# Preparing each stage in the stage ahead of it, and moving one round of weight planes

## The chip, the cores and the metric

One core of a Trainium2 chip runs the whole program. The metric is the device time of one execution in microseconds; the median of three runs stands for a kernel.

Five engines work from queues of their own: TensorE (PE), VectorE (DVE), ScalarE (ACT), GpSimd (POOL) and SyncE (SP, which here only issues DMAs and waits for them). Each engine takes its queue in order; between engines the order is set by semaphores, written out by hand.

## The reference, cut to what matters

The input is X, 1024 tokens of 512 features (4 sequences of 256). Six residual steps follow, each on a layer norm of X (no weight, no bias):

```python
x = x + 0.5 * ffn0(layernorm(x))     # one 512x512 matrix with a LoRA update, and a bias
x = x + attention0(layernorm(x))     # 32 heads, low-rank q and kv, keys picked by an indexer
x = x + 0.5 * ffn0(layernorm(x))     # the same weights again
x = x + 0.5 * ffn1(layernorm(x))     # SwiGLU, 512 -> 1376 -> 512, weights quantised to NF4 and back
x = x + attention1(layernorm(x))     # 32 heads, 8 kv heads, 16 cached blocks of 32 keys ahead
x = x + 0.5 * ffn1(layernorm(x))
```

In attention0 an indexer of 16 heads gives each query a score for each key, and only the 128 best keys under the causal mask are attended. In ffn1 the three matrices are rounded, in blocks of 64, to the nearest of 16 NF4 codes times the block's largest magnitude. All is float32; the kernel splits each float32 operand into a high and a low part and takes three matmuls for one product.

## The kernel before, in words

X stays in SBUF as 8 tiles of 128 tokens. The stages follow each other as blocks: `setup`, `ffn0` (called f0), `latents`, `indexer`, `attention0`, a `recycle` that frees the semaphores, `ffn0` again (f1), `ffn1` (g0), `attention1`, `ffn1` (g1), `store`. A block ends when the queues of all its engines have ended, so the slowest queue of a stage holds the next stage.

**Norms** (class `Norm`, L125 to L220). Every stage with a norm works through the same steps: `sums` on DVE per tile (L159), `variance` (L165, L167), a root on ACT (`scalar_std`, L204), `refine` on DVE (L225 to L233; reciprocal and one Newton step on 128x8 values), `rows` on DVE per tile (L177, writes z), a turn on PE (L219), the high part on ACT (L209) and the low part on DVE (L199). A stage's sums are mostly taken in the stage ahead as its tiles become final; variance, root, refine and the first rows stand at the start of the stage itself. f0 and f1 take all eight sums at their own start.

**setup and f0.** `setup` (L236) loads the LoRA factors, w0 and X, forms the update on PE (L287), adds it to w0 on DVE (L281) and stores the sum to DRAM (L257). f0 and f1 load it back (L554), split it on ACT (L587) and POOL (L562), and do a turn and a product for each tile. In f0, SP also runs the `gather`: it reads the list of chosen cache blocks (L1801) and, for each of 16, copies the block's keys and values from DRAM to DRAM (L1806); it waits for them all before its queue ends.

**latents** (L831) loads its projection and four tables on SP (L868 and after), splits the projection on ACT (L910) and POOL (L877), and projects each tile.

**Planes.** The rounding to NF4 is done by 15 comparisons (planes) per part; a round is three parts, 45 planes. A part is loaded by ACT's queue; `prepare` on DVE (L467 to L474) and `pool_scale` on POOL (L480) bring it to its block's scale; ACT (L429, Sign) or DVE (L491) makes each plane; PE adds it up with two matmuls (L523, L524); DVE scales the sum (L499), PE turns it (L533), ACT copies it (L436) and stores it (L441). The 11 rounds lie beside other work: one in each four heads of the indexer, one in each of the groups 1 to 7 of attention0.

**indexer** (L1050). Per head: PE makes the query product (12 matmuls) and the scores (12), ACT splits q (L1171), the head's weights (L1166) and takes the relu (L1176), DVE subtracts (L1216) and adds the scores (L1222), POOL subtracts (L1095). At its end POOL's `affine_select` (L1118) writes the scores from which TopK picks.

**attention0** (L1248), 8 groups of 4 heads. Group 0 (`first`) carries no planes: DVE runs TopK (16 rounds, L1009 to L1024) while the group's eight query parts are rotated: ACT copies the product (L1588) and its swapped form (L1582), POOL multiplies and adds (L1356, L1363, L1366), ACT takes the high part (L1577), POOL the low part (L1350). In the other groups DVE takes over the swapped form. Then, for each group, a fill part and eight units: scores with the mask added on PE (L1435), exponentials on ACT (L1622), normalising on POOL (L1400), turns on PE (L1451), products with v. The output projection of a group is done in the next group; that of the last one is left for the end.

**store** (L2440) writes X back with one DMA of 2 MB.

Of the kernel before, what the change touches and what calls it, by code (L numbers as in the profile page):

```python
# [71 lines left out]
NF_BESIDE = IDX_H // 4  # L72
# [66 lines left out]
class Norm:  # L139
# [4 lines left out]
    def __init__(self, c, ctx, name, banks=(0, 1), later=None):  # L144
# [3 lines left out]
        sem = lambda n: c.sem(f"{name}_{n}")  # L148
# [4 lines left out]
        sb = lambda n, s, d=F32: ctx.enter_context(nc.sbuf_tensor(f"{name}_{n}", s, d))  # L153
        self.stats, self.mv = sb("stats", [P, TT, 6]), sb("mv", [P, TT, 2])
        self.tmp = sb("tmp", [P, 5, TT])
        self.z = c.z
# [23 lines left out]
    def vector(self, dve, after=lambda t: None, summed=False):  # L180

        if not summed:
            for t in range(TT):
                self.sums(dve, t)
        self.variance(dve, 0, TT)
        self.refine(dve, 0, TT)
        for t in range(TT):
            self.rows(dve, t)
            if t:
                self.low(dve, t - 1)  # L190
                after(t - 1)
        self.low(dve, TT - 1)
        after(TT - 1)
# [12 lines left out]
    def scalar_hi(self, act, t):  # L206
# [3 lines left out]
                               ACT.Copy).then_inc(self.hi_done, 1)  # L210

# [25 lines left out]
def setup(c):  # L237

    nc = c.nc
    with ExitStack() as ctx:  # L240
        sb = lambda n, s, d=F32: ctx.enter_context(nc.sbuf_tensor(n, s, d))
        w_raw, la, lb, lw = sb("w_raw", [P, KT, D]), sb("lora_a", [P, D]), sb("lora_b", [P, D]), sb("lora_w", [P, 1])
        loaded, ident_made, scaled, merged = c.sem("su_loaded"), c.sem("su_ident"), c.sem("su_scaled"), c.sem("su_mm")
        summed, kept = c.sem("su_summed"), c.sem("su_kept")
        x_loaded = c.sem("su_x")
        with nc.Block() as block:

            @block.sync
            def _(sp):
                sp.dma_start(la[:, :], c.ins["lora_a"]).then_inc(loaded, 16)  # L250
                sp.dma_start(lb[:, :], c.ins["lora_b"]).then_inc(loaded, 16)
                sp.dma_start(lw[:, :], c.ins["lora_w"].unsqueeze(1).broadcast_to([LORA_N, LORA_R]).unsqueeze(2)
                             ).then_inc(loaded, 16)
                sp.dma_start(w_raw[:, :, :], c.ins["w0"].rearrange("(k p) n -> p k n", p=P)).then_inc(loaded, 16)
                sp.dma_start(c.X[:, :, :], c.ins["x"].rearrange("(t p) n -> p t n", p=P)).then_inc(x_loaded, 16)
                sp.wait_ge(summed, KT)
                sp.dma_start(c.w0.rearrange("(k p) n -> p k n", p=P), w_raw[:, :, :]).then_inc(kept, 16)  # L257
                sp.wait_ge(kept, 16)
                sp.wait_ge(x_loaded, 16)

            @block.gpsimd
            def _(pool):
# [6 lines left out]
                c.dequant.pool_tables(pool)  # L269

            @block.vector
            def _(dve):
                dve.wait_ge(ident_made, 2)
                c.dequant.vector_tables(dve)
                dve.wait_ge(loaded, 64)
# [263 lines left out]
def ffn0(c, name, following, beside=None):  # L539

    nc = c.nc
    with ExitStack() as ctx:
        norm = Norm(c, ctx, name)
        product, biased, added = c.sem(f"{name}_product"), c.sem(f"{name}_biased"), c.sem(f"{name}_added")
        sb = lambda n, s, d=F32: ctx.enter_context(nc.sbuf_tensor(f"{name}_{n}", s, d))
        w, wh, wl, bias = (sb("w", [P, KT, D]), sb("wh", [P, KT, D], F32R), sb("wl", [P, KT, D], F32R),
                           sb("bias", [P, D]))
        w_loaded, bias_loaded, w_hi, w_lo = (c.sem(f"{name}_{n}") for n in ("w_loaded", "bias_loaded", "w_hi", "w_lo"))
        job = beside(c, ctx) if beside else None
        with nc.Block() as block:  # L550

            @block.sync
            def _(sp):
                sp.dma_start(w[:, :, :], c.w0.rearrange("(k p) n -> p k n", p=P)).then_inc(w_loaded, 16)  # L554
                sp.dma_start(bias[:, :], c.ins["bias"].partition_broadcast(P)).then_inc(bias_loaded, 16)
                if job:
                    job(sp)
# [7 lines left out]
            def _(pe):  # L565
# [10 lines left out]
                for t in range(TT):  # L576
                    norm.turn(pe, t)
                    if t == 1:
                        pe.wait_ge(w_lo, 1)
# [2012 lines left out]
```

## Time and profile before

| | |
|---|---|
| median of 3 runs | 2606.31 us (2603.94 to 2606.52) |
| profiled execution | 2605.33 us, span 2603.4 us |
| mean granted clock of TensorE | 0.961 |
| PE busy | 2366.1 us, 91%, 13466 matmuls |
| DVE, ACT, POOL busy | 1538.1 us (59%), 1197.5 us (46%), 862.4 us (33%) |

The share of busy time is a mean over stages that differ. The page's second part shows them: it cuts the span into 40 slices of 65 us, and each digit is a tenth of a slice.

```profile
PE   5589779898989996999899999999999999997998
PEclk8689889999999997999999999999999999998999
```

The first slice holds setup and f0, the second latents; the third to the fifth are mostly the indexer, and the fifth and sixth hold attention0's group 0.

### The profile page before, as it was taken

The page shows a single profiled execution, that of the slowest core. Times are in us where ns is not written, and L with a number is a line of the kernel's source. Part 1 is how long each engine was busy: PE and PEld are TensorE (multiplying, and loading weights), DVE is VectorE, ACT ScalarE, POOL GpSimd, SP SyncE. Part 2 cuts the span into 40 slices and gives each one's busy share as a digit, 9 for nine tenths or more (in the row PEclk, how much of TensorE's full clock was granted, in tenths as well). Part 3 has the DMA queues.
Part 4 walks back from the last instruction along what each step waited for, and adds up shares of the span by engine and source line. Part 5 has one row for each costly group of instructions (what it writes and reads, how often), then busy time and mean ns, then how long its engine had stood idle before and what let it go on. Part 6 is the DMA issues. An engine that isn't in the chain of part 4 may idle for free. (4 is left out here: it accounts for less than half of the span.)

```text
span 2603.4 us, 38334 instructions
## 1 busy us (share of the span) xinstructions
PE 2366.1 (91%) x13466; PEld 1956.4 (75%) x13466; DVE 1538.1 (59%) x2986; ACT 1197.5 (46%) x2509; POOL 862.4 (33%) x982
## 2 busy tenths in 40 slices
PE   5589779898989996999899999999999999997998
PEld 3456556676666764887788898989898888986886
DVE  6566777666766666433566666666656566666421
ACT  1344356556665652322554454545454545543311
POOL 0022265443544430003252535353443525221000
PEclk8689889999999997999999999999999999998999
DMA  4023001101111001300001010101001010002200
GB/s 155 22 74 102 30 33 53 49 17 57 50 50 52 21 21 63 91 26 33 17 9 41 9 41 9 41 9 38 13 1 42 9 41 9 9 10 73 61 1 33
DMA packets 64045, 98.66 MB, mean 38 GB/s; under 512 B 6778, under 2 KB 35194, under 8 KB 62330
## 3 DMA queue, kind: packets, MB, share of 16 engines
q1 hardware_dynamic: 54074, 78.50, 9.2%
q10 hardware_dynamic: 9792, 17.83, 2.2%
q8 instruction: 106, 1.74, 0.3%
q14 instruction: 73, 0.60, 0.1%
HBM read 84.51 MB, written 15.99 MB: 39 GB/s over the span
## 5 line engine op out<-in xcount | busy, mean ns | idle before, releaser
L2076 POOL TENSOR_SCALAR a_prob<-a_prob,a_rec 128x768 f32<-128x768 f32 x256 | 233.5, 912 | 587.0 <-DVE a_rec L2345 586.9
L2240 ACT ACTIVATE a_ph<-psum 128x768 fp32r<-128x768 f32 x256 | 208.0, 813 | 429.5 <-PE psum L2117 429.5
L2350 DVE TENSOR_TENSOR a_pl<-psum,a_ph 128x768 fp32r<-128x768 f32 x256 | 244.9, 957 | 116.4 <-ACT a_ph L2240 116.1
L2339 DVE TENSOR_REDUCE a_nmax<-psum 128x1 f32<-128x768 f32 x256 | 244.3, 954 | 54.6 <-PE psum L87 53.5
L87 PE MATMUL psum<-a_ph,a_vh 128*128 128x256 f32 x768 | 234.7, 306 | 10.4 <-DVE a_ol L2356 9.3
L2233 ACT ACTIVATE a_prob<-psum,a_nmax 128x768 f32<-128x768 f32 x256 | 229.9, 898 | 17.6 <-DVE a_nmax L2339 16.4
L87 PE MATMUL psum<-a_pl,a_vh 128*128 128x256 f32 x768 | 216.7, 282 | 0.0
L87 PE MATMUL psum<-a_ph,a_vl 128*128 128x256 f32 x768 | 216.7, 282 | 0.0
L2117 PE MATMUL psum<-ident,a_prob 128*128 128x128 f32 x1536 | 211.2, 274 | 5.4 <-DVE a_pl L2350 2.8
L2117 PEld LDWEIGHTS psum<-ident,a_prob 128*128 128x128 f32 x1536 | 178.6, 140 | 23.1 <-issue 10.3
L87 PE MATMUL psum<-a_kh,a_qh 128*128 128x384 f32 x512 | 173.5, 339 | 1.4 <-DVE a_ql L2364 1.4
L87 PE MATMUL psum<-a_kh,a_ql 128*128 128x384 f32 x512 | 172.7, 337 | 0.0
L87 PE MATMUL psum<-a_kl,a_qh 128*128 128x384 f32 x512 | 171.9, 336 | 0.0
L1875 POOL TENSOR_TENSOR a_rot<-a_raw,a_tables 128x320 f32<-128x320 f32 x128 | 111.9, 900 | 173.2 <-DMA a_raw<-in_group 173.0
L87 PE MATMUL psum<-a_woh,a_oh 128*128 128x512 f32 x384 | 156.2, 407 | 10.1 <-DVE a_ql L2364 10.1
L429 ACT ACTIVATE dq_plane_a<-dq_v,dq_sides 128x512 f16<-128x512 f32 x235 | 158.6, 718 | 8.1 <-ACT dq_turned L436 4.3
L1400 POOL TENSOR_SCALAR a_prob<-a_prob,a_rec 128x128 f32<-128x128 f32 (+1 forms) x256 | 107.2, 440 | 165.1 <-DVE a_rec L1757 164.8
L87 PEld LDWEIGHTS psum<-a_ph,a_vh 128*128 128x128 f32 x768 | 145.6, 190 | 18.5 <-issue 14.2
L87 PE MATMUL psum<-a_wol,a_oh 128*128 128x512 f32 x384 | 152.8, 398 | 0.0
L87 PE MATMUL psum<-a_woh,a_ol 128*128 128x512 f32 x384 | 152.7, 398 | 0.0
L2371 DVE TENSOR_TENSOR X<-psum,X 128x512 f32<-128x512 f32 x128 | 88.5, 692 | 105.7 <-PE psum L87 105.0
L87 PEld LDWEIGHTS psum<-a_pl,a_vh 128*128 128x128 f32 x768 | 146.6, 191 | 1.5
(295 smaller groups left out, 6420.8 us busy)
## 6 DMA issues: line engine op xcount, KB each, us to landing
a_raw<-in_group SPq DMA_DIRECT2D x8, 2048.0 KB, 8.5
a_raw<-in_group SPq DMA_DIRECT2D x8, 1536.0 KB, 7.5
g_wl<-dequantised SPq DMA_DIRECT2D x22, 512.0 KB, 3.5
dq_v<-in_nf ACTq DMA_DIRECT2D x35, 256.0 KB, 2.7
dequantised<-dq_turned ACTq DMA_DIRECT2D x33, 256.0 KB, 2.1
a_raw_o<-in_wo SPq DMA_DIRECT2D x16, 512.0 KB, 3.7
ix_raw<-in_idx_wq SPq DMA_DIRECT2D x16, 256.0 KB, 2.7
g_wl<-dequantised SPq DMA_DIRECT2D x44, 48.0 KB, 2.3
```

The lines of the kernel that those rows point to most:

```text
L87: last = pe.matmul(out, w, x, start=start and i == 0, stop=stop and i == n - 1)
L429: dq.c.nc.scalar.activation(dq.plane_a[:, self.a_slot(k), :], dq.v[:, p, :], ACT.Sign, bias=dq.sides[:, s:s + 1], scale=dq.side[s][0]).the ...
L1400: nc.gpsimd.tensor_scalar(x, x, rec[:, u % 2, 2 * h + t:2 * h + t + 1], 1.0, ALU.mult, ALU.mult).then_inc(normed, 1)
L1875: nc.gpsimd.tensor_tensor(rot[:, i, :, :], x[:, :, :, side], table, ALU.mult).then_inc(self.rot_part, 1)
L2076: nc.gpsimd.tensor_scalar(prob[:, v % 2, :], prob[:, v % 2, :], rec[:, v % 2:v % 2 + 1], 1.0, ALU.mult, ALU.mult).then_inc(normed, 1)
L2117: last = pe.transpose(c.psum[:, 4 + k // 3, (k % 3) * P:(k % 3 + 1) * P], prob[:, v % 2, k * P:(k + 1) * P], c.ident[:, :])
L2233: nc.scalar.activation(prob[:, s, :].rearrange("p (a n) -> p a n", a=2), c.psum[:, 2 * s:2 * s + 2, 0:HK], ACT.Exp, bias=nmax[:, s:s + 1], ...
L2240: nc.scalar.activation(key_tiles(ph[:, (v // 2) % 2, :, (v % 2) * P:(v % 2 + 1) * P]), turned_banks, ACT.Copy).then_inc(pt_hi, 1)
L2339: nc.vector.tensor_reduce(nmax[:, s:s + 1], c.psum[:, 2 * s:2 * s + 2, 0:HK], mybir.AxisListType.XY, ALU.max, negate=True).then_inc(maxed, 1)
L2350: nc.vector.tensor_tensor(key_tiles(pl[:, m, :, cols]), turned_banks, f32(key_tiles(ph[:, m, :, cols])), ALU.subtract).then_inc(pt_lo, 1)
L2371: nc.vector.tensor_tensor(c.X[:, t, :], bank, c.X[:, t, :], ALU.add).then_inc(work_read, 1)
```

## The change

Five parts. (1) The indexer's first four heads run without planes; its other twelve heads carry three rounds instead of four. attention0 carries a round in each of its eight groups, group 0 too; there ACT makes planes 0 to 13 between the query parts, DVE plane 14 inside TopK, and the rest follow as in the other groups. A second part of that round is prepared at the indexer's end. (2) `Norm.begin` takes refine for the first four tiles and the first two rows; each stage calls it, with sums, variance and root, at the end of the stage ahead. The stage itself begins with the variance of tiles 4 to 7 and refines them at t = 4. The kernel has one z for all stages; f1's semaphores are set anew behind `recycle` (`resume`). (3) `setup` takes over f0's norm and splits w0 straight from SBUF; X is loaded in four pieces. The store of w0 to DRAM moves into f0's SP queue, and at attention0's end w0 is loaded and split for f1. (4) latents' loads move into f0's SP queue ahead of the gather, its split into f0 (ACT at t = 2, and POOL); f1's SP queue sends the first three chunks of g0. (5) The block `store` goes; g1 stores each tile as it is added.

```diff
-NF_BESIDE = IDX_H // 4
+NF_BESIDE = IDX_H // 4 - 1
...
+    def begin(self, dve):
+
+        self.refine(dve, 0, self.HALF)
+        self.rows(dve, 0)
+        self.rows(dve, 1)
 
...
-    def vector(self, dve, after=lambda t: None, summed=False):
-
-        if not summed:
-            for t in range(TT):
-                self.sums(dve, t)
-        self.variance(dve, 0, TT)
-        self.refine(dve, 0, TT)
+    def vector(self, dve, after=lambda t: None):
+
+        self.variance(dve, self.HALF, TT)
         for t in range(TT):
-            self.rows(dve, t)
+            if t == self.HALF:
+                self.refine(dve, self.HALF, TT)
+            if t >= 2:
+                self.rows(dve, t)
             if t:
                 self.low(dve, t - 1)
                 after(t - 1)
...
-                sp.dma_start(la[:, :], c.ins["lora_a"]).then_inc(loaded, 16)
-                sp.dma_start(lb[:, :], c.ins["lora_b"]).then_inc(loaded, 16)
+                def two(i):
+                    sp.dma_start(c.X[:, 2 * i:2 * i + 2, :], c.ins["x"].rearrange("(t p) n -> p t n", p=P)
+                                 [:, 2 * i:2 * i + 2, :]).then_inc(x_loaded[i], 16)
+
+                sp.dma_start(la[:, :], c.ins["lora_a"]).then_inc(lora, 16)
+                sp.dma_start(lb[:, :], c.ins["lora_b"]).then_inc(lora, 16)
                 sp.dma_start(lw[:, :], c.ins["lora_w"].unsqueeze(1).broadcast_to([LORA_N, LORA_R]).unsqueeze(2)
-                             ).then_inc(loaded, 16)
-                sp.dma_start(w_raw[:, :, :], c.ins["w0"].rearrange("(k p) n -> p k n", p=P)).then_inc(loaded, 16)
-                sp.dma_start(c.X[:, :, :], c.ins["x"].rearrange("(t p) n -> p t n", p=P)).then_inc(x_loaded, 16)
-                sp.wait_ge(summed, KT)
-                sp.dma_start(c.w0.rearrange("(k p) n -> p k n", p=P), w_raw[:, :, :]).then_inc(kept, 16)
-                sp.wait_ge(kept, 16)
-                sp.wait_ge(x_loaded, 16)
+                             ).then_inc(lora, 16)
+                two(0)
+                sp.dma_start(w_raw[:, :, :], c.ins["w0"].rearrange("(k p) n -> p k n", p=P)).then_inc(w_loaded, 16)
+                for i in range(1, HALF):
+                    two(i)
...
+                for k in range(KT):
+                    pool.wait_ge(w_hi, k + 1)
+                    nc.gpsimd.tensor_tensor(wl[:, k, :], w_raw[:, k, :], f32(wh[:, k, :]), ALU.subtract).then_inc(w_lo, 1)
...
                 nc.vector.tensor_scalar(lb[:, :], lb[:, :], lw[:, 0:1], float(ALPHA) / LORA_R, ALU.mult, ALU.mult
                                         ).then_inc(scaled, 1)
+                sums(0)
+                sums(1)
                 for k in range(KT):
-                    dve.wait_ge(merged, k + 1)
-                    nc.vector.tensor_tensor(w_raw[:, k, :], c.bank(k), w_raw[:, k, :], ALU.add).then_inc(summed, 1)
+                    add(k)
+                    if k in (1, 2):
+                        sums(k + 1)
+                norm.variance(dve, 0, HALF)
+                norm.begin(dve)
+                for t in range(HALF, TT):
+                    sums(t)
+
+            @block.scalar
+            def _(act):
+                for k in range(KT):
+                    act.wait_ge(summed, k + 1)
+                    nc.scalar.activation(wh[:, k, :], w_raw[:, k, :], ACT.Copy).then_inc(w_hi, 1)
+                norm.scalar_std(act, 0, HALF)
...
-                sp.dma_start(w[:, :, :], c.w0.rearrange("(k p) n -> p k n", p=P)).then_inc(w_loaded, 16)
                 sp.dma_start(bias[:, :], c.ins["bias"].partition_broadcast(P)).then_inc(bias_loaded, 16)
-                if job:
-                    job(sp)
+                job.sync(sp)
 
             @block.gpsimd
             def _(pool):
-                pool.wait_ge(w_hi, 1)
-                nc.gpsimd.tensor_tensor(wl[:, :, :], w[:, :, :], f32(wh[:, :, :]), ALU.subtract).then_inc(w_lo, 1)
+                job.gpsimd(pool)
...
             def _(act):
-                act.wait_ge(w_loaded, 16)
-                nc.scalar.activation(wh[:, :, :], w[:, :, :], ACT.Copy).then_inc(w_hi, 1)
-                norm.scalar_std(act)
-                for t in range(TT):
-                    norm.scalar_hi(act, t)
+                norm.scalar(act, lambda t: job.scalar(act) if t == 2 else None)
+                following.scalar_std(act, 0, HALF)
...
                         sums(t - 3)
+                    if t - 3 == HALF - 1:
+                        following.variance(dve, 0, HALF)
...
                 norm.vector(dve, after)
                 sums(TT - 3)
                 add(TT - 2)
+                dve.wait_ge(norm.z_turned, TT)
+                following.begin(dve)
                 add(TT - 1)
                 sums(TT - 2)
                 sums(TT - 1)
...
+                else:
+                    rows = c.out.rearrange("(t p) n -> p t n", p=P)
+                    for t in range(TT):
+                        sp.wait_ge(added, t + 1)
+                        sp.dma_start(rows[:, t, :], c.X[:, t, :]).then_inc(stored, 16)
+                    sp.wait_ge(stored, TT * 16)
...
+    def sync(self, sp):
+        c = self.c
+        sp.dma_start(self.w[:, :, :], c.ins["proj"].rearrange("(k p) n -> p k n", p=P)).then_inc(self.loaded, 16)
+        sp.dma_start(c.w0.rearrange("(k p) n -> p k n", p=P), self.kept[:, :, :]).then_inc(self.stored, 16)
+        sp.dma_start(self.qw[:, :], c.ins["q_norm"].partition_broadcast(P)).then_inc(self.tables, 16)
+        sp.dma_start(self.kw[:, :], c.ins["kv_norm"].partition_broadcast(P)).then_inc(self.tables, 16)
+        sp.dma_start(self.cos[:, :, :], c.ins["key_cos"].rearrange("(h p) n -> p h n", p=P)).then_inc(self.tables, 16)
+        sp.dma_start(self.sin[:, :, :], c.ins["key_sin"].rearrange("(h p) n -> p h n", p=P)).then_inc(self.tables, 16)
+        self.gathering(sp)
+        sp.wait_ge(self.stored, 16)
+
+    def scalar(self, act):
+        act.wait_ge(self.loaded, 16)
+        for k in range(KT):
+            self.c.nc.scalar.activation(self.wh[:, k, :], self.w[:, k, :], ACT.Copy).then_inc(self.hi, 1)
+
+    def gpsimd(self, pool):
+        for k in range(KT):
+            pool.wait_ge(self.hi, k + 1)
+            self.c.nc.gpsimd.tensor_tensor(self.wl[:, k, :], self.w[:, k, :], f32(self.wh[:, k, :]), ALU.subtract
+                                           ).then_inc(self.lo, 1)
...
+    def sync(self, sp):
+        for n in range(self.SENT):
+            self.chunks.load(sp, n)
+
...
@@ -1111,9 +1203,12 @@
                 pool.wait_ge(masked, 1)
                 nc.gpsimd.affine_select(out=c.mask[:, :, 0:P], in_=c.mask[:, :, 0:P], compare_op=ALU.is_ge, fill=NEG,
                                         base=0, pattern=[[0, B], [-1, P]], channel_multiplier=1).then_inc(masked, 1)
+                for e in range(4):
+                    w_low(e + 2, e % 2)
                 with pool.Fori(0, NF_BESIDE - 1) as i:
                     four(i)
                 four(NF_BESIDE - 1, last=True)
+                beside.pool_scale(pool, NF_BESIDE, 1)
                 pool.wait_ge(summed, IDX_H * B + 2 * B)
                 nc.gpsimd.affine_select(out=work[:, :, :], in_=score[:, :, :], compare_op=ALU.is_ge, fill=NEG,
                                         base=P, pattern=[[0, B], [-1, S]], channel_multiplier=1).then_inc(base, 1)
...
                         if not (last and e == 3):
-                            head(i * 4 + (e + 1), 1 - e % 2)
+                            head(i * 4 + (e + 5), 1 - e % 2)
                         if e:
                             beside.tensor_turn(pe, i, e - 1)
                         beside.tensor_planes(pe, i, planes_at(2 * e))
-                        score_of(i * 4 + e, e % 2)
+                        score_of(i * 4 + (e + 4), e % 2)
 
                 beside.tensor_begin(pe)
                 head(0, 0)
+                for e in range(4):
+                    head(e + 1, 1 - e % 2)
+                    score_of(e, e % 2)
                 with pe.Fori(0, NF_BESIDE - 1) as i:
                     four(i)
                 four(NF_BESIDE - 1, last=True)
...
+                for e in range(4):
+                    q_high(e, e % 2)
+                    split_w(e + 2, e % 2, (e + 2) // 2)
+                    if e:
+                        relu_of(e - 1, 1 - e % 2)
+                with act.Fori(0, NF_BESIDE - 1) as i:
                     four(i)
                 four(NF_BESIDE - 1, last=True)
                 relu_of(IDX_H - 1, 1)
...
-                four(0, first=True)
-                with dve.Fori(1, NF_BESIDE) as i:
+                for e in range(4):
+                    q_low(e, e % 2)
+                    if e:
+                        adds(e - 1, 1 - e % 2)
+                with dve.Fori(0, NF_BESIDE) as i:
                     four(i)
                 adds(IDX_H - 1, 1)
-
-
-def attention0(c, topk, opening, spare):
+                beside.prepare(dve, NF_BESIDE, 1)
...
+                sp.wait_ge(absorbed, NG0 * 2 + 1)
+                sp.wait_ge(raw_read, NG0 * 2 + 1)
+                sp.wait_ge(w_part, NG0 * 2 + 1)
+                sp.dma_start(f32(wl1[:, :, :]), c.w0.rearrange("(k p) n -> p k n", p=P)).then_inc(joint_in, 16)
...
+                        if u == 0:
+                            beside.pool_scale(pool, g, 2)
+                    beside.pool_scale(pool, g + 1, 0)
+                    beside.pool_scale(pool, g + 1, 1)
 
                 groups(pool, group)
+                for k in range(KT):
+                    pool.wait_ge(joint_hi, k + 1)
+                    nc.gpsimd.tensor_tensor(wl1[:, k, :], f32(wl1[:, k, :]), f32(wh1[:, k, :]), ALU.subtract
+                                            ).then_inc(joint_lo, 1)
...
                         if k:
                             swapped(k - 1)
                             q_high(k - 1)
+                        else:
+                            beside.load(act, g, 2)
+                        beside.scalar_planes(act, g, product_planes(k) if k < 7 else fill_planes[:2])
...
                 groups(act, group)
-                beside.scalar_end(act, NF_BESIDE + NG0 - 1)
+                act.wait_ge(joint_in, 16)
+                for k in range(KT):
+                    nc.scalar.activation(wh1[:, k, :], f32(wl1[:, k, :]), ACT.Copy).then_inc(joint_hi, 1)
+                following.scalar_std(act, 0, TT // 2)
+                beside.scalar_end(act, NF_BESIDE + NG0)
...
-                        topk.vector(dve, lambda r: weights() if r == 1 else None)
+                        topk.vector(dve, lambda r: weights() if r == 1 else
+                                    beside.vector_planes(dve, g, range(14, 15)) if r == 12 else None)
...
-                        if not first:
-                            beside.vector_planes(dve, g - 1, product_planes(k))
-
-                    if not first:
-                        beside.vector_scale(dve, g - 1, 0)
+                        beside.vector_planes(dve, g, product_planes(k))
+
+                    beside.vector_scale(dve, g, 0)
                     if not first:
                         q_low(NQ - 1)
-                        beside.vector_planes(dve, g - 1, fill_planes)
+                    beside.vector_planes(dve, g, fill_planes)
...
                 groups(dve, group)
                 for t in range(TT):
                     add(NG0 - 1, t)
+                    dve.wait_ge(added, NG0 * TT - TT + t + 2)
+                    following.sums(dve, t)
+                    if t == TT // 2 - 1:
+                        following.variance(dve, 0, TT // 2)
+                    if t == TT - 3:
+                        following.begin(dve)
...
+                    if t == TT // 2:
+                        following.variance(dve, 0, TT // 2)
+                    if t == TT - 2:
+                        dve.wait_ge(norm.z_turned, TT)
+                        following.begin(dve)
                 sums(TT - 1)
```

## Rows read from the trace of the kernel before

**Rows 1.** Stretches: us from the start, length, each engine's busy time (instructions), clock, DMA

```profile
19.70:67.30 47.60, 28.77 (x128) 23.21 (x128) 32.68 (x62) 9.44 (x12) 4.50 (x1) 0.79 0.39 116
134.50:299.60 165.10, 153.10 (x792) 101.59 (x792) 105.95 (x265) 78.44 (x120) 36.69 (x32) 0.97 0.26 81
299.60:385.50 85.90, 60.58 (x294) 44.97 (x294) 69.60 (x239) 39.99 (x118) 51.53 (x71) 0.80 0.07 25
466.80:551.50 84.70, 76.61 (x439) 57.03 (x438) 56.53 (x121) 50.53 (x139) 38.06 (x51) 0.96 0.13 44
636.20:717.90 81.70, 73.64 (x438) 54.08 (x438) 55.94 (x121) 50.60 (x139) 38.01 (x51) 1.00 0.14 46
```

**Rows 2.** What PE waited for: us in total, times, longest

```profile
PE psum L219 <- DVE z L177: 72.4, 13, 18.9
...
PE psum L1435 <- DVE mask L1024: 4.6, 1, 4.6
```

**Rows 3.** Timeline of PE: start, length, line, operation, idle time before it and releaser

```profile
33.02 1.97 PE L219 MATMUL psum<-ident,z 128*128 128x128 f32 x8 [18.85 <-DVE z L177]
...
79.49 1.97 PE L219 MATMUL psum<-ident,z 128*128 128x128 f32 x8 [17.05 <-DVE z L177]
```

**Rows 4.** Timeline of SP: first and last pair of the gather, latents' first load

```profile
26.89 0.69 SPq L1806 DMA_DIRECT2D k_chosen<-in_k_cache  x1
...
64.30 0.53 SPq L1806 DMA_DIRECT2D v_chosen<-in_v_cache  x1
...
67.31 0.42 SPq L868 DMA_DIRECT2D lt_w<-in_proj  x1
```

**Rows 5.** Timeline of f0's start, POOL and DVE

```profile
27.26 4.50 POOL L562 TENSOR_TENSOR f_wl<-f_w,f_wh 128x2048 fp32r<-128x2048 f32 x1 [24.90 <-ACT f_wh L587]
...
28.97 2.81 DVE L227 TENSOR_TENSOR f_tmp<-f_tmp 128x8 f32<-128x8 f32 x1
```

**Rows 6.** Timeline of the indexer's first round: a prepare, a slot of planes

```profile
152.31 0.68 DVE L467 TENSOR_REDUCE dq_amax<-dq_v 128x8 f32<-128x512 f32 x1
...
153.19 0.39 PE L523 MATMUL psum<-dq_plane_d,dq_limbs 128*128 128x512 f16 x1
...
153.58 1.04 POOL L480 TENSOR_TENSOR dq_v<-dq_v,dq_inv 128x512 f32<-128x512 f32 x1 [5.32 <-DVE dq_inv L474]
...
156.04 0.58 PE L87 MATMUL psum<-ZH,ix_wh 128*128 128x512 f32 x1
```

**Rows 7.** Groups by line and shape in the stretch 184 to 222

```profile
L533 PE MATMUL psum<-ident,dq_scaled 128*128 128x128 f32 x12 | 1.8, 272 | 0.0
```

**Rows 8.** Timeline of group 0's query part: ACT and POOL

```profile
317.35 0.42 ACT L1577 ACTIVATE a_qh<-a_qf 128x256 fp32r<-128x256 f32 x1 [2.81 <-POOL a_qf L1366]
...
318.50 0.59 ACT L1582 ACTIVATE a_sw<-psum 64x512 f32<-64x512 f32 x1
...
319.43 1.27 POOL L1363 TENSOR_TENSOR a_sw<-a_sw,a_sinq 64x512 f32<-64x512 f32 x1
...
322.09 0.42 ACT L1577 ACTIVATE a_qh<-a_qf 128x256 fp32r<-128x256 f32 x1 [2.99 <-POOL a_qf L1366]
```

**Rows 9.** Timeline of groups 0 and 2: first turn of probabilities, planes on ACT

```profile
360.66 0.33 PE L1451 MATMUL psum<-ident,a_prob 128*128 128x128 f32 x1 [0.96 <-POOL a_prob L1400]
...
485.15 1.32 ACT L429 ACTIVATE dq_plane_a<-dq_v,dq_sides 128x512 f16<-128x512 f32 x2
...
516.14 0.33 PE L1451 MATMUL psum<-ident,a_prob 128*128 128x128 f32 x1 [0.29 <-POOL a_prob L1400]
```

**Rows 10.** Timeline of f1's start: sums and first turn

```profile
979.98 4.85 DVE L159 BATCH_NORM_STATS2 f_stats<-X 128x6 f32<-128x512 f32 x8 [1.56 <-PEq L2510]
...
993.49 1.97 PE L219 MATMUL psum<-ident,z 128*128 128x128 f32 x8 [15.80 <-DVE z L177]
```

**Rows 11.** What SP waited for at the end

```profile
SPq L2443 <- DMA out<-X: 6.7, 1, 6.7
```

**Rows 12.** Page, part 6: issues, KB each, median us to landing

```profile
dequantised<-dq_turned ACTq DMA_DIRECT2D x33, 256.0 KB, 2.1
```

More of the change, by code:

```diff
@@ L837, in latents, with __init__, beside, gpsimd @@
+class FirstChunks:
+    SENT = 3
+    def __init__(self, chunks):
+        self.chunks = chunks
+    def beside(self, ctx):
+        return self
+    def sync(self, sp):
+        for n in range(self.SENT):
+            self.chunks.load(sp, n)
+    def gpsimd(self, pool):
+        pass
+    def scalar(self, act):
+        pass
+def latents(c, norm, spare, projection):
     nc = c.nc
@@ L908, in _ @@
             def _(act):
-                act.wait_ge(w_loaded, 16)
-                nc.scalar.activation(wh[:, :, :], w[:, :, :], ACT.Copy).then_inc(w_hi, 1)
-                norm.scalar_std(act)
-                for t in range(TT):
-                    norm.scalar_hi(act, t)
-                    if t:
-                        sums(act, t - 1)
+                norm.scalar(act, lambda t: sums(act, t - 1) if t else None)
                 sums(act, TT - 1)
@@ L1232, in four @@
                         beside.vector_planes(dve, i, planes_at(2 * e))
-                        if not (first and e == 0):
-                            adds(n - 1, 1 - par)
+                        adds(i * 4 + (e + 3), 1 - par)
                         beside.vector_planes(dve, i, planes_at(2 * e + 1))
@@ L1522, in group @@
                             output(g - 1, EARLY + k)
-                        if not first and k:
-                            beside.tensor_planes(pe, g - 1, product_planes(k - 1))
+                        if k:
+                            beside.tensor_planes(pe, g, product_planes(k - 1))
                     if first:
@@ L1545, in group @@
                             scores(g, u + 2)
-                        if u in (3, 7) and not first:
-                            beside.tensor_turn(pe, g - 1, (u + 1) // 4)
+                        if u in (3, 7):
+                            beside.tensor_turn(pe, g, (u + 1) // 4)
                         turn(g, u)
@@ L1603, in group @@
                             q_high(k - 1)
-                        if not first:
-                            if k == 0:
-                                beside.load(act, g - 1, 2)
-                            beside.scalar_planes(act, g - 1, product_planes(k) if k < 7 else fill_planes[:2])
+                        if k == 0:
+                            beside.load(act, g, 2)
+                        beside.scalar_planes(act, g, product_planes(k) if k < 7 else fill_planes[:2])
                     q_high(NQ - 1)
@@ L1644, in group @@
                             o_high(u - 2)
-                        if u in (3, 7) and not first:
-                            beside.scalar_copy(act, g - 1, (u + 1) // 4)
+                        if u in (3, 7):
+                            beside.scalar_copy(act, g, (u + 1) // 4)
                         act.wait_ge(turned, n + 3)
@@ L1760, in group @@
                     maxes(1)
-                    if not first:
-                        beside.vector_planes(dve, g - 1, unit_planes(0))
+                    beside.vector_planes(dve, g, unit_planes(0))
                     recip(0)
@@ L1769, in group @@
                             o_low(u - 2)
-                        if u in (3, 7) and not first:
-                            beside.vector_scale(dve, g - 1, (u + 1) // 4)
+                        if u in (3, 7):
+                            beside.vector_scale(dve, g, (u + 1) // 4)
                         if u + 2 < NU:
@@ L2467, in macaron @@
         c.ident = sb(whole, "ident", [P, P])
+        c.z = sb(whole, "z", [P, 2, D])
+        f1 = Norm(c, whole, "f1")
         with ExitStack() as ctx:
+            joint = Region(c, ctx, 2 * KT * D, "joint")
+            split = lambda n: (joint.place(f"{n}_{x}", at, [P, KT, D], F32R) for x, at in (("wh", 0), ("wl", KT * D)))
+            w0h, w0l = split("f0")
+            w1h, w1l = split("f1")
             c.ident_bf = sb(ctx, "ident_bf", [P, P], BF16)
```

222 lines of the change are left out of this document (108 added, 114 removed).

## The prediction

> **What bounds the kernel now.** I read the page first: PE is busy for 91% of the span (the table above), so time can be won in two ways only: by taking matmuls out of stretches where PE is full, or by closing the stretches where it is empty. The table of stretches [rows 1] gives both kinds. An attention group with planes keeps PE at 73.6 to 76.6 us of 81.7 to 84.7; attention0's group 0 has 60.58 of 85.90, a hole of 25. The list of PE's waits then names the largest other hole: 72.4 us in 13 waits of a norm's first turns for the row tile z [rows 2]. PE's own timeline shows where: 18.85 us ahead of f0, 17.05 ahead of latents [rows 3], 15.80 ahead of f1 [rows 10]; the other ten share 20.7. Last, the SP queue during f0 [rows 4]: the gather's 32 copies start at 26.89 and 64.30, and latents' first load leaves at 67.31. With fifteen pitches between the first and the last pair, one pair takes 37.4/15 = about 2.5 us, whatever the engines do. So f0 has a floor that is SP's and not PE's.
>
> The profiled execution took 2605.33 us, 1.9 outside its span and 1.0 under the median shown. All terms below are against it.
>
> **Setup, f0 and the way to latents.** The moved norm, the split from SBUF and the X loads shorten what precedes f0's first turn, now at 33.02 [rows 3]. In setup DVE now also does the eight sums (4.85 us for eight [rows 10], half of them among the four adds), variance, refine and two z rows, and ACT a root. With those sums behind the last add, whose w0 comes a little later than before behind the first tiles of X, I get a setup that ends at 20.8 instead of 19.7 [rows 1], and f0's PE starts some 12 us earlier than 33.02. But that is no gain by itself. SP in f0 now issues the w0 store and five loads ahead of the gather. Their issues (about 0.45 us each, by the 0.42 of lt_w [rows 4]) make 2.7 to 3.4 us, and 2.2 MB goes into the queue ahead of the index load. Before, the first copy came 7.2 us after the block began (26.89 [rows 4] less 19.7); I take 10.4 now, 3.2 more, all issue time. From there 37.4 us to the last pair's second copy and 2.5 until it has landed: latents starts its first turn at about 20.8 + 10.4 + 37.4 + 2.5 + 0.6 = 71.7, where it was 79.49: **-7.8**. Bounds: the new loads cost the gather nothing (-11), or delay its index by 4 us more (-4). f0's PE work, 28.77 us [rows 1], starts at 21; with DVE's tail all of it has ended by about 54, so some 15 us of what was saved in front of f0 vanish under the gather. Inside latents the second half's refine moves into the loop at t = 4. It is a string of small operations on DVE, one of them the form of [rows 5]; at 0.2 us each for six, an estimate by the three that end a `prepare` between 152.99 and 153.58 [rows 6], it is 1.2 us; it may hide or not, I take **+0.6** (0 to 1.2).
>
> **Indexer.** Four heads lose 45 planes. In the trace one slot of seven planes runs from 153.19 to 156.04 on PE, which is full there [rows 6]: 0.407 each, 18.3 for 45. The twelve turns of a round are 1.8 us of work on PE [rows 7], in part overlapped: 18.3 to 20.1 so far. The first matmul behind a slot shows 0.58 us instead of the 0.39 of the plane's [rows 6]; eight such changes of kind a round give up to 1.5 more. I take **-20.2** (-18.3 to -21.6). A head without planes then is (38.0 - 20.2)/4 = 4.5 us on PE, by a round of 38.0 [rows 7]. Over the whole indexer ACT is busy 78.44 us and POOL 36.69 of 165.10, planes included, 4.9 and 2.3 a head, and DVE 105.95, 6.6 a head [rows 1]; two thirds of the 45 planes a round stand on DVE and a third on ACT, which leaves all three under 4.5. Nothing else becomes the limit.
>
> At the end one `prepare` and its `pool_scale` come between the last add of scores and the selection that TopK needs, and DVE and POOL have nothing beside them there: from 152.31 to the end of the scale at 154.62 is 2.31 us [rows 6], with a semaphore **+2.4** (1.0, the scale alone, if DVE finishes before the last adds; 2.5).
>
> **Group 0 takes 45 planes.** Its hole is not one idle stretch. For each of the eight query parts POOL is in a closed ring: ACT writes a_qh at 317.35, the swapped copy at 318.50 and the next a_qh at 322.09, 4.74 later, having waited 2.99 for POOL [rows 8]. The two new planes (1.32 us for two [rows 9]) stand in ACT's queue behind a_qh and ahead of the next copies. Their place matters: the swapped copy then ends at 319.09 + 1.3 = 320.4, whereas POOL began its sine product on it at 319.43 [rows 8]. I read +1.0 to +1.1 per ring, six or seven rings, three planes in the first: the query part gets 6.9 longer although ACT has 2.99 free in each. TopK on DVE, for whose mask PE waits 4.6 us [rows 2], covers 1.8 of it (the last ring's product and the heads' scores need PE for the rest of that wait): the first turn of probabilities, at 360.66 [rows 9], comes about 5.1 later. From there to the group's end took 385.50 - 360.66 = 24.8; in group 2, with planes, 551.50 - 516.14 = 35.4 [rows 1, 9]. So +10.5, and with 0.7 for matmuls at half clock **+16.3**. Bounds: the planes of the query part fit into ACT's waits and only the units grow (+10.5); a full group's PE time over group 0's, 76.61 less 60.58 [rows 1], and the whole ring slip of 6.9 on top (+23). Plane 14 inside TopK's rounds adds one short DVE operation to a chain that the ring now outlasts. Group 1 finds its predecessor's last part to store: +0.4, by one DMA issue [rows 4].
>
> **The three later boundaries.** f1's first turn comes 15.80 us after PE's last work [rows 10]; the sums of 4.85, the load and split of w0 (POOL alone 4.50 in f0 [rows 5]) and the refine now lie beside attention0's last outputs. What stays: DVE's last sums and the part of `begin` that the last adds push back, some 2.9; the recycling and the block's end, 1.56 [rows 10]; the semaphores set anew and two waits, 1.1. That is 5.6 of 15.80: **-10.2** (-8 to -11.5). g0 and g1, whose first turns have their share of the 20.7 us of the ten smaller waits, lose variance, root and rows ahead of the first turn but keep two last sums (4.85/4 = 1.2) and the block's end, and 1.2 comes back at t = 4: **-0.3** and **-0.7**.
>
> Here a row and the Trainium skill speak against the change together. f0's refine shows one DVE operation on 128x8 that lasts 2.81 us and ends as POOL's 4.50 us subtraction of the split ends [rows 5]. The page "SBUF — State Buffer", section "Who interferes with whom", says that DVE and GpSimd share a port pair as an exclusive lock, and that a DVE instruction with two inputs in SBUF waits out a GpSimd instruction that reads it. By that rule the refine, moved beside the four smaller subtractions at attention0's end, would lose up to one of them, an estimate of 1.1 us, and the f1 term would be -9.1. The sum takes no collision, as `begin` stands ahead of the last adds.
>
> **Store.** SP's only wait at the end, 6.7 us for one 2 MB store [rows 11], becomes the landing of a last tile of 256 KB. Stores of that size took 2.1 [rows 12]; behind three others a little more, 2.4: **-4.3** (-3 if the pieces queue up for 1.6 us more, -4.8 at best). The Trainium skill, page "DMA: Bandwidth & Descriptors", section "Bandwidth", asks for transfers of 1 MiB and more and gives 32% efficiency at 64 KB; if the last four tiles went at that page's 138 GB/s, an estimate of 7.6 us for 1 MB, the gain would be about 2. The row of 2.1 us for single stores says otherwise, and it decides.
>
> **Sum.** -7.8 + 0.6 - 20.2 + 2.4 + 16.3 + 0.4 - 10.2 - 0.3 - 0.7 - 4.3 = -23.8: 2581.5 for an execution like the profiled one, and **2582** for the median, which lay 1.0 higher. Of 38 us taken away in the indexer and ahead of latents and f1, group 0 takes 16 back. Beside it stands the clock: groups with planes came in two lengths, 84.70 at a granted clock of 0.96 and 81.70 at 1.00 [rows 1]; by the windows of all eight two were long. Each can fall either way, 3 us a group, which is why the range is not narrower.
>
> **Rivals.** *The front gains in full* (2564): the gather overlaps the extra loads and PE sets the end of f0, a further 17. Against it: the SP rows, whose pitch doesn't depend on PE. Chance 0.07. *The planes fit into group 0* (2576): POOL's ring does not slip, since ACT waits 2.99 in each; against it the order in ACT's queue. 0.20. *Group 0 or the clock comes out worse* (2590): +23 instead of +16.3, or two more long groups. For it: POOL is busy 51.53 of 85.90 there, DVE 69.60 [rows 1]. 0.17. *The boundaries do not close* (2594): a block ends with its slowest queue, and that is DVE, which now carries the next norm; if each stage ends as much later as the next starts earlier, f1 keeps some 8 and latents 5. In that case the change doesn't do what it says. 0.08. *Slower*: PE runs at half clock through group 0's unit part. The mean granted clock over the group is 0.80 [rows 1], so a part of it runs at the lower level of 1.2 GHz, and planes that come one pair at a time between waits could leave it there. The 35.4 us of the units would double, +35: 2617. It takes the whole gain once 24 us are lost to it, and shows as slower from 30. Against it: in the other seven groups the same planes run at 0.96 to 1.00 [rows 1]. 0.03. My own forecast: 0.45.
>
> **Range and chances.** What a measurement of this kernel tells from no change is 0.2%, 5.2 us: faster is below 2601.1, slower above 2611.5. The terms' bounds (front 3.5, group 0 6, f1 1.7, store 1) and two groups' clock (6) make about 9 either way; with the rivals at 2576 and 2590 inside and half of that at 2594, 2569 to 2595. Faster 0.93: all cases but the last and a tail of the fourth. Same 0.04, slower 0.03.
>
> **What would show it.** Right: latents' first turn near 72 with PE idle for over 15 us ahead of it and the last gather copy just before; the heads without planes at 4.2 to 4.6 us each; group 0 near 102 us with a ring of 5.8; f1's first turn under 6 us after attention0's last PE work; the last wait near 2.4. Wrong: latents before 65 (PE, not the gather, was the limit) or group 0 under 97 or over 108 (the ring's slip misread). What would overturn it all is a granted clock near 0.5 in group 0's units.

## The result, and the profile after

The changed kernel takes 2566.87 us (median of 4 runs, 2565.96 to 2568.57), the kernel before 2605.12 in runs beside it: ratio 0.9861, 95% interval 0.9847 to 0.9875, so 38 us less. Forecast were 2582 and a range of 2569 to 2595. The sign was right, the gain was over half as large again as forecast (38 us, not 24), and the time lies 2 us under the range.

The profiled execution took 2568.57 us, span 2566.8. PE's timeline gives the marks by which the two spans are compared, stretch by stretch (the last column has the terms of the prediction):

| stretch (us) | before | after | difference | forecast |
|---|---|---|---|---|
| start to latents' first turn | 79.49 | 74.52 | -4.97 | -7.8 |
| latents, to the indexer's first head | 60.93 | 61.32 | +0.39 | +0.6 |
| indexer, to attention0's first matmul | 159.99 | 141.28 | -18.71 | -17.8 |
| group 0 | 85.09 | 101.68 | +16.59 | +16.3 |
| groups 1 to 7 | 577.63 | 573.62 | -4.01 | +0.4 |
| last outputs, to f1's first turn | 30.36 | 20.39 | -9.97 | -10.2 |
| f1, to g0's first product | 45.16 | 42.79 | -2.37 | -0.3 |
| g0's products | 189.10 | 185.85 | -3.25 | 0 |
| attention1 to its last matmul | 1164.09 | 1162.56 | -1.53 | 0 |
| to g1's first product | 15.88 | 14.52 | -1.36 | -0.7 |
| g1's products | 187.22 | 185.05 | -2.17 | 0 |
| to the end of the span | 8.46 | 3.20 | -5.26 | -4.3 |
| sum | | | -36.6 | -23.8 |

Down to f1's first turn the terms hold within 1 us but for the front, 2.8 short, and the length of groups 1 to 7. Below it, three stretches moved that the change seems not to touch: the products of g0, attention1 and those of g1. First the marks that answer to [rows 3] and [rows 10], in PE's timeline of the changed kernel:

```profile
74.52 1.94 PE L244 MATMUL psum<-ident,z 128*128 128x128 f32 x8 [21.35 <-PEq L602]
...
972.81 1.97 PE L244 MATMUL psum<-ident,z 128*128 128x128 f32 x8 [5.83 <-DVEq L168]
```

The releaser ahead of latents is no longer a z of DVE: PE waits 21.35 us at the end of f0's block (L602). SP's timeline shows for what, as in [rows 4]:

```profile
33.60 0.69 SPq L1919 DMA_DIRECT2D k_chosen<-in_k_cache  x1
...
71.59 0.53 SPq L1919 DMA_DIRECT2D v_chosen<-in_v_cache  x1
```

From the first copy to the last it is 38.0 us, where the kernel before took 37.4, while PE had ended at 53.17; latents begins 2.9 us behind the last copy. For group 0, ACT's timeline answers to [rows 8]; the ring is 5.75 us, where 5.8 was forecast:

```profile
312.15 0.42 ACT L1685 ACTIVATE a_qh<-a_qf 128x256 fp32r<-128x256 f32 x1 [2.79 <-POOL a_qf L1474]
...
317.90 0.42 ACT L1685 ACTIVATE a_qh<-a_qf 128x256 fp32r<-128x256 f32 x1 [2.78 <-POOL a_qf L1474]
```

SP's last wait, 6.7 us in [rows 11], is 1.7 for the landing of the last tile:

```profile
SPq L726 <- DMA out<-X: 1.7, 1, 1.7
```

Now the stretches that nobody priced. The view by stretches, for PE alone (start and end, length, busy time and matmul count, granted clock, DMA): g0's products before,

```profile
1038.60:1227.80 189.20, 189.10 (x818) 0.99 0.15 46
```

and after:

```profile
1015.60:1201.40 185.80, 185.79 (x818) 0.99 0.12 37
```

As many matmuls, PE full, the same clock, and 3.3 us less. So the matmuls have become shorter on average.

### The profile page after: what moved, and what is told of

The parts are those of the page before. It is cut to its first block and busy times, and to the rows that moved or that the text cites. A ratio compares the mean times of both kernels' runs of the same rounds, so it can differ in the third digit from the quotient of the medians.

```text
span 2566.8 us, 38348 instructions
## 1 busy us (share of the span) xinstructions
PE 2350.3 (92%) x13466; PEld 1948.2 (76%) x13466; DVE 1532.0 (60%) x3006; ACT 1203.6 (47%) x2533; POOL 864.2 (34%) x991
## 5 line engine op out<-in xcount | busy, mean ns | idle before, releaser
L2346 ACT ACTIVATE a_prob<-psum,a_nmax 128x768 f32<-128x768 f32 x256 | 229.7, 897 | 17.7 <-DVE a_nmax L2453 17.5
L483 ACT ACTIVATE dq_plane_a<-dq_v,dq_sides 128x512 f16<-128x512 f32 x245 | 166.1, 719 | 6.1 <-ACT dq_turned L490 3.4
```

What stands on the lines that cost most here:

```text
L483: dq.c.nc.scalar.activation(dq.plane_a[:, self.a_slot(k), :], dq.v[:, p, :], ACT.Sign, bias=dq.sides[:, s:s + 1], scale=dq.side[s][0]).the ...
L2346: nc.scalar.activation(prob[:, s, :].rearrange("p (a n) -> p a n", a=2), c.psum[:, 2 * s:2 * s + 2, 0:HK], ACT.Exp, bias=nmax[:, s:s + 1], ...
```

## Experiments

**What makes the matmuls of g0, attention1 and g1 shorter?** From start to start, a ZH matmul of 512 columns took 233.5 ns before (mean of 1030 in g0 and g1) and 227.4 after. The diff gives these matmuls no new shape; it changes where their operands lie, by the order of two allocations (the five parts above do not name it):

```diff
         with ExitStack() as l1:
+            c.region = Region(c, l1, 2 * FC * 3 * D)
             c.ZH, c.ZL = sb(l1, "ZH1", [P, KT, T], F32R), sb(l1, "ZL1", [P, KT, T], F32R)
...
-            c.region = Region(c, l1, 2 * FC * 3 * D)
```

A matmul has two operands: the stationary one (the weights, loaded ahead of it) and the moving one. ZH and ZL, the high and low part of the turned norm, are the moving operands here and g_wh and g_wl, ffn1's weights in `region`, the stationary ones; in the products with g_hh and g_hl, the hidden layer, g_wh and g_wl move. Before, the second ZH starts at byte 33408 of a partition and g_wh at 72032, that is at 0 and 32 modulo 64; after, at 173088 and 37920, both at 32 modulo 64. Theory A: what counts is that the two operands of a matmul start alike modulo 64. Theory B: it is the place, high or low. Two kernels with one gap of 32 bytes tell them apart.

```diff
+            sb(l1, "gap", [P, 8])        # changed kernel, ahead of ZH1 and ZL1
```

> The changed kernel with 32 bytes of unused space ahead of the second ZH and ZL, so that ZH moves from byte 173088 to 173120 of each partition (from 32 to 0 modulo 64), ZL and all that lies behind it likewise, while g_wh stays at 37920 (32 modulo 64). Theory A, a matmul of 512 columns has a shorter pitch when its moving and its stationary operand start alike modulo 64 bytes: ZH matmuls of g0, attention1 and g1 go from 227 ns back to about 233.5, as in the kernel before (1824 of them by 5 to 6.5 ns, +11), those with g_hh and g_hl (215840 then, 32 modulo 64 like g_wh) from 233 to 230 (-1.6): about 2576 us against 2566.9. Theory B, it is where in SBUF the operands lie (ZH at the top of it, weights below, against the reverse before): pitches stay, 2567.

2572.93 us, ratio 0.9873 (0.9859 to 0.9888). ZH matmuls went back to 233.4 ns and those with g_hh and g_hl from 232.7 to 229.8, as A has it; g0's and g1's products became 2.3 and 1.3 us longer. In the whole time A's 9 us were not seen, 1 to 3 by the ratio with a width of 4: the pitch (the time from start to start) is clear, the total too coarse. Attention1 shows why: it took 1166.26 us here, but the two kernels below with the gather and with ACT's planes moved, whose operands lie there as in the changed kernel, also took 1165.98 and 1165.92, against 1162.56 in the changed kernel and 1162.46 when it ran again. The mean granted clock of the stage was 0.990 and 0.991 in the three long ones and 0.994 in the two short ones.

```diff
+            sb(l1, "gap", [P, 8])        # kernel before, ahead of c.region
```

> The kernel before with 32 bytes of unused space ahead of the region of g0, attention1 and g1, so that g_wh moves from 72032 (32 modulo 64) to 72064 (0 modulo 64) under a ZH at 33408 (0 modulo 64); nothing else is changed. Theory A (same start modulo 64): ZH matmuls of g0, attention1 and g1 from 233.5 to 227 to 229 ns, those with g_hh stay at 230: 2594 to 2596 us against 2605.1. Theory B (place in SBUF): no change, 2605.

2595.5 us, ratio 0.9958 (0.9946 to 0.997): 32 empty bytes make the kernel before 11 us faster (8 to 14 by the interval); in the trace g0's and g1's products are 4.8 and 4.5 us shorter and attention1, at a clock of 0.990, is not. All 512-column matmuls of g0 and g1 take 227 ns, those with g_hh too, for which A had 230; in attention1 those with ZH still take 229.7. The view by stretches shows it in 150 us of g1's products, PE alone, by the number of matmuls: before,

```profile
2430.00:2580.00 150.00, 150.00 (x648) 1.00 0.00 1
```

the changed kernel,

```profile
2400.00:2550.00 150.00, 150.00 (x657) 1.00 0.04 13
```

the changed kernel with ZH shifted by 32 bytes,

```profile
2403.00:2553.00 150.00, 150.00 (x648) 1.00 0.04 13
```

and the kernel before with g_wh shifted by 32 bytes:

```profile
2419.00:2569.00 150.00, 150.00 (x664) 1.00 0.00 1
```

B falls: both shifts leave the place as it was. But A's wording does not fit the changed kernel's own trace either. ZH and g_wh start there at 32 modulo 64, g_hh at 0. In g1 a run of ZH matmuls goes over to one with g_hh and back (start times in the first column):

```profile
2425.48 0.40 PE L87 MATMUL psum<-ZH,g_wl 128*128 128x512 f32 x1
2425.72 0.39 PE L87 MATMUL psum<-g_wh,g_hh 128*128 128x512 f32 x1
...
2428.28 0.39 PE L87 MATMUL psum<-g_wh,g_hl 128*128 128x512 f32 x1
2428.51 0.39 PE L87 MATMUL psum<-ZH,g_wh 128*128 128x512 f32 x1
```

The last ZH matmul of a run has operands that start alike and yet takes 235 ns (mean of 42 such places in g0 and g1); the last with g_hl has unlike ones and takes 227 (36 places). With ZH shifted to 0 and g_hh to 32, the same two take 234 and 226. What fits all four is this: a matmul is long when its moving operand and the weights of the matmul that comes next start unlike. It doesn't fit everything: in the kernel before and with ZH shifted, the first seven matmuls with g_hh behind a run of ZH take 232 on average, though all starts are alike there, and only then 227. With 32 bytes more in the other places too, everything at 0:

```diff
-        swap, scales = sb("swap", [P, P]), sb("scales", [P, 1])
+        swap, scales, _ = sb("swap", [P, P]), sb("scales", [P, 1]), sb("gap", [P, 8])
...
-        nmax, den, rec = sb("nmax", [P, 2, 4]), sb("den", [P, 2, 4]), sb("rec", [P, 2, 4])
+        nmax, den, rec, _ = sb("nmax", [P, 2, 4]), sb("den", [P, 2, 4]), sb("rec", [P, 2, 4]), sb("gap2", [P, 8])
...
-        nmax, den, rec = sb("nmax", [P, 2]), sb("den", [P, 2]), sb("rec", [P, 2])
+        nmax, den, rec, _ = sb("nmax", [P, 2]), sb("den", [P, 2]), sb("rec", [P, 2]), sb("gap", [P, 8])
...
+        sb(whole, "gap0", [P, 8])
...
+            sb(l1, "gap1", [P, 8])
```

> The changed kernel with five gaps of 32 bytes, so that every operand of a 512-column matmul in both halves starts at a multiple of 64 bytes (g_hh, g_hl, a1_oh, a1_ol, g_wh, ZH among them). Theory A (start modulo 64 sets the pitch, and both at 0 is the good case): matmuls with g_hh and g_hl from 233 to 227 (528 of them, -3.2), those with a1_oh and a1_ol from 233 to 227 (768, -4.4), ZH stays at 227; some 8 us under the changed kernel run beside it, 2559. Theory B (only the pair ZH and g_wh matters, by chance of this layout): no change.

2562.65 us beside 2567.87 for the changed kernel in the same runs (ratios 0.9853 and 0.9870, whose intervals overlap): 5, not 8, of which g0's and g1's products give 3.7. Those with g_hh came to 227 as expected; those with a1_oh only from 234 to 231.3, so A does not account for them. Last, the same kernel with gap1 ahead of ZH instead, so that ZH alone starts at 32:

> The aligned kernel with one of its 32-byte gaps put ahead of the second ZH and ZL instead of behind the tables: ZH starts at 32 modulo 64, g_wh, g_hh, a1_wh, a1_woh and a1_oh stay at 0. Theory A (the two operands must start alike): ZH matmuls of g0 and g1 go from 227 to 233 ns and those with g_hh stay at 227, 2567 to 2569 us against the aligned kernel's 2562.7. Theory C (what counts is that the weights start at 0, wherever ZH starts): all stay at 227, 2562.

2575.42 us, ratio 0.9888 (0.9871 to 0.9905), 7 more than A's 2567 to 2569; g0's and g1's products are 7.2 us longer than with all at 0, attention1 4.5 (its clock 0.991 instead of 0.994). In 150 us of g1 there are 663 matmuls with all at 0,

```profile
2396.00:2546.00 150.00, 150.00 (x663) 1.00 0.04 13
```

and 648 here:

```profile
2405.00:2555.00 150.00, 150.00 (x648) 1.00 0.03 10
```

ZH matmuls are back at 233.5. So the weights' start alone does not do it: the moving operand and the weights must be alike. The matmuls with g_hh, whose own operands both start at 0 here, show 229.8, not the 227 that A had: again it is the first seven behind a run of ZH. Why these stay long is open. That the unit is 64 bytes is not shown: where the starts are on record, the alike pairs lie a multiple of 256 bytes apart (135168, 38656, 177920) and the unlike ones 32 off that; distances of 64 or 128 were not tried.

**Does the gather alone hold f0?**

```diff
-        self.gathering(sp)                 # Projection.sync, in f0
+            @block.sync                    # in latents
+            def _(sp):
+                gathering(sp)
```

> The changed kernel with the gather of the cache blocks in SP's queue of latents instead of f0's. If the gather alone holds f0's end, PE's wait of 21.35 us ahead of latents shrinks to some 3 and latents' first turn comes near 56 instead of 74.5; the gather's 46 us hide in latents' 55: about 2548.5 us against 2566.9. If latents' end, or another load of f0, takes its place, or the copies slow latents: 2555 or more.

2552.12 us, ratio 0.9793 (0.978 to 0.9806): 17.7 us better than the changed kernel by the two ratios. That is 3.6 above the 2548.5 expected, as much as attention1 is longer in this trace (1165.98 for 1162.56). PE's wait is 2.93 us, and SP's last copy leaves 10 us ahead of the end of latents' last matmul on PE (105.2):

```profile
55.61 1.94 PE L244 MATMUL psum<-ident,z 128*128 128x128 f32 x8 [2.93 <-PEq L602]
```

```profile
95.27 0.53 SPq L1922 DMA_DIRECT2D v_chosen<-in_v_cache  x1
```

So the step holds that what was saved ahead of f0 vanished under the gather, with 18.4 us (21.35 less 2.93) where the prediction said 15.

**Is it the place of ACT's planes that lengthens group 0's ring?**

```diff
                         if k:
                             swapped(k - 1)
-                            q_high(k - 1)
...
                         beside.scalar_planes(act, g, product_planes(k) if k < 7 else fill_planes[:2])
+                        if k:
+                            q_high(k - 1)
```

> The changed kernel with ACT's two planes of each query part of group 0 ahead of the high part of the part before, that is inside ACT's wait for POOL, instead of behind it. If the ring over POOL, ACT and POOL is what the planes lengthened (5.76 us a part against 4.74 before), it goes back to 4.75: six rings by 1.0, less what TopK then holds back: 2561 to 2563 us against 2566.9. If TopK or the planes on PE set the query part: no change, 2567.

The ring is 4.75 us again, with the same planes in it:

```profile
309.76 0.42 ACT L1685 ACTIVATE a_qh<-a_qf 128x256 fp32r<-128x256 f32 x1 [1.65 <-POOL a_qf L1474]
...
314.51 0.42 ACT L1685 ACTIVATE a_qh<-a_qf 128x256 fp32r<-128x256 f32 x1 [1.64 <-POOL a_qf L1474]
```

Group 0 takes 98.45 us instead of 101.68: of six microseconds, 3.2 are left, because PE now waits 5.2 us for the scaled sum of the first part, which DVE makes behind TopK. The 2561 to 2563 us expected were not reached: 2568.11, ratio 0.985 (0.9837 to 0.9863). By the ratios that is 3 us less than the changed kernel, within their intervals, and attention1 is 3.4 longer in this trace (1165.92); so the 3.2 us are shown in group 0's length, not in the time.

**What is the moved round worth by itself?** Kernel before with the indexer's and attention0's part of the change, without anything prepared ahead (the first of the five parts alone).

> The kernel before with the moved round alone: three rounds in the indexer, eight in attention0, the second part prepared at the indexer's end; no stage is prepared ahead, no split or load is moved, the store stays. By the prediction's terms -20.2 + 2.4 + 16.3 + 0.4 = -1.1, by the trace of the changed kernel -18.7 + 16.6 = -2.1: 2604 to 2606 beside 2605 to 2607 for the kernel before. If the round were worth much of the whole gain of 38, 2590 or less; if group 0 paid more than the indexer saves, 2610 or more.

2598.92 beside 2601.58 us, ratio 0.9989 (0.998 to 0.9998): 3 us. In its trace the indexer is 141.39 long and group 0 102.36, together 1.3 less than before. So the other 35 of the 38 us belong to the preparing, the layout and the clock.

**Together, and the measure beside it.**

> The changed kernel with the gather in latents (-17.7 by its ratio), ACT's planes inside its wait in group 0 (-3) and all starts at multiples of 64 bytes (-8): if the three add up, 2538 us; if one hides another, 2545 or more.

> The changed kernel itself, on the chip of these runs, as the measure for them: 2566 to 2569 us by all theories.

2542.53 us (ratio 0.9772, 0.9759 to 0.9786) and 2567.87 (0.987): 25 us between the two, where the three alone gave 17.7, 3 and 5. Within the intervals they add up; the 2538 expected had 8 for the starts. This kernel is faster than both.

## Why the prediction was wrong

- **The step that failed** is the first one, that time can be won in two ways only: matmuls taken out, or empty stretches closed. There was a third, the length of a matmul. The prediction's sum has no term for g0's, attention1's and g1's products, which is to put them at 0; they gave 3.25, 1.53 and 2.17 us. How much of that is the pitch: in g0 and g1 the 32-byte shift of ZH gave 2.3 and 1.3 back, 3.6 in all, more than the 2 us by which the range was missed. Attention1's 1.53 is not shown to be pitch, as the same layout took 1162.5 and 1166.0 there.
- **The length of groups 1 to 7** gave -4.0 where +0.4 stood. Two of seven were long before (84.7 beside 81.7, at a clock of 0.96), one after (83.3). The prediction named this and widened its range for it, but kept 0 as the value. It is no work of the change that any run shows, and without these 4.4 us the time would have lain within the range: that it fell under it is in part chance.
- **f1 to g0** was mis-sized (-2.37 for -0.3): the wait of g0's first turn fell by 2.3 (5.15 to 2.88), and refine at t = 4, charged with 1.2 us, cost 0.5, as g0's first product came 9.98 instead of 9.45 us behind the first turn; f1 itself took 0.6 less. In g1 it was 0.97 more against 2.33 less.
- **The store** gave 5.26 instead of 4.3: SP's last wait was 1.7 us, not 2.4.
- **The front** was 2.8 short, in the other direction: setup ended at 22.5, not 20.8, the first copy came 11.1 us into f0, not 10.4, and the copies took 38.0, not 37.4. Of setup's 1.7 the variance is 0.9: it took 1.04 us beside POOL's split (0.17 in f0).
- **Right by mechanism and size**: the indexer (PE's part 20.8 for 20.2, a head without planes 4.2 us, the end 2.0 longer for 2.4), ring, group 0 (16.59 for 16.3), f1's boundary (9.97 for 10.2). Of the rivals, none came: the planes did not fit (the ring did slip), the boundaries did close, the granted clock over group 0 rose from 0.81 to 0.90.
- **The rule on the shared ports** (the Trainium skill, "SBUF — State Buffer", "Who interferes with whom") was set at 1.1 us for f1's refine. There it cost nothing, as POOL's split had ended 4 us before (each step of the refine 0.16 us). In f0 the trace agrees with it: beside POOL's split three steps of f0's second refine, two of which take both inputs from SBUF, lasted 1.1 us each, hidden by the gather:

```profile
31.34 5.06 POOL L920 TENSOR_TENSOR lt_wl<-lt_w,lt_wh 128x464 fp32r<-128x464 f32 x4 [13.93 <-ACT lt_wh L915]
...
33.03 1.11 DVE L254 TENSOR_TENSOR f_tmp<-f_tmp 128x4 f32<-128x4 f32 x1
```

## What to carry to other kernels

When a change moves tensors in SBUF, compute their start addresses before and after, and ask of every stage where PE is full whether the moving operands and the weights still start alike (here a multiple of 256 bytes apart, not 32 off it); a gap of 32 bytes was worth 11 us in the kernel before. A stage that is held by a transfer queue gives nothing for a faster engine: find the stage in which that queue is idle and move the transfers there (18 us). What is put into an engine's wait must stand in the queue where the wait is, ahead of the instruction that waits.

## What the runs showed of the hardware

- A 512-column float32r matmul at 2.4 GHz (granted clock 1.00) takes 227 ns from start to start when its moving operand and the weights of the next matmul start alike in a partition, and 233 to 235 when the starts are 32 bytes off: 657 to 664 against 648 matmuls in 150 us. Three pairs of kernels that differ by one 32-byte gap, or by its place, show it, in both directions. Matmuls with g_hh just behind a run of long ones took 232 for seven places although theirs were alike, and those with a1_oh stayed at 231 with all at 0; what holds them was not tried.
- The gather's copies from DRAM to DRAM, two to a pair and issued by SP, came at 2.4 to 2.5 us a pair in f0 and in latents alike (15 pitches in 37.3 and 36.6 us).
- Four 256 KB stores issued 0.7 us apart landed 2.0 us after their issue each, and the wait for the last was 1.7 us; one store of 2 MB had cost 6.7 us of waiting.
